# A routed and shared gated MLP on one core: x1 laid out by contraction half, the residual added in place, and offsets for the slots of the gated activations

## The diff under test

`x1`, `x1_hi` and `x1_lo` keep their size, but a pair's region is ordered by contraction half first and by item second. A half of both items is then one run of 512 columns, and one item is two runs of 256. The final addition writes into `x1` in place of `y`, which is gone; the store reads `x1`, and `x1_make` waits for the stores of the pair whose region it takes. `hid_hi` and `hid_lo` grow from 1536 to 1792 columns, and their three slots start at columns 8, 560 and 1144: 32, 192 and 480 bytes modulo 1024.

```diff
--- before.py
+++ after.py
@@ -49,6 +49,8 @@
 
     LAG = 2
     HB = 3
+    HID_AT = (8, 560, 1144)
+    HID_WIDTH = 1792
     RAW = 4
     SPLIT = 4
     AHEAD = 2
@@ -106,8 +108,7 @@
         w_hi, w_lo = sb("w_hi", [P, SPLIT, QW], F32R), sb("w_lo", [P, SPLIT, QW], F32R)
         gelu = sb("gelu", [P, 2, PT])
         hid = sb("hid", [P, 2, PT])
-        hid_hi, hid_lo = sb("hid_hi", [P, HB, PT], F32R), sb("hid_lo", [P, HB, PT], F32R)
-        y = sb("y", [P, KH, PT])
+        hid_hi, hid_lo = sb("hid_hi", [P, HID_WIDTH], F32R), sb("hid_lo", [P, HID_WIDTH], F32R)
 
         def bank(name):
             return ctx.enter_context(nc.psum_tensor(name, [P, PT], F32))
@@ -157,19 +158,22 @@
 
         def x1_item(tile, it, i):
 
-            return tile[:, cols(parity(it) * (ITEMS * IC) + i * IC, IC)]
+            v = tile[:].rearrange("p (n t) -> p n t", t=T)
+            start = parity(it) * (KH * ITEMS) + i
+            if isinstance(start, int):
+                return v[:, start:start + (KH - 1) * ITEMS + 1:ITEMS, :]
+            return v[:, bass.DynSlice(start, KH, ITEMS), :]
 
         def x1_chunk(tile, it, i, k):
 
-            return tile[:, cols(parity(it) * (ITEMS * IC) + i * IC + k * T, T)]
+            return tile[:, cols(parity(it) * (KH * PT) + k * PT + i * T, T)]
 
         def x1_pair(tile, it, k):
 
-            v = tile[:].rearrange("p (n t) -> p n t", t=T)
-            start = parity(it) * (ITEMS * KH) + k
-            if isinstance(start, int):
-                return v[:, start:start + (ITEMS - 1) * KH + 1:KH, :]
-            return v[:, bass.DynSlice(start, ITEMS, KH), :]
+            return tile[:, cols(parity(it) * (KH * PT) + k * PT, PT)]
+
+        def hid_slot(tile, s):
+            return tile[:, HID_AT[s % HB]:HID_AT[s % HB] + PT]
 
         def cols(start, n):
             return slice(start, start + n) if isinstance(start, int) else bass.ds(start, n)
@@ -196,7 +200,7 @@
             def store_y(it):
                 for m in range(KH):
                     sp.wait_ge(y_done, it * KH + (m + 1))
-                    sp.dma_start(outT_v[:, m, cols(it * PT, PT)], y[:, m, :]).then_inc(y_stored[m], 16)
+                    sp.dma_start(outT_v[:, m, cols(it * PT, PT)], x1_pair(x1, it, m)).then_inc(y_stored[m], 16)
 
             def load_pair(it, first=False, last=False):
                 for r in range(ROUTED):
@@ -305,7 +309,7 @@
                     act.wait_ge(hid_done, it * STEPS + (s + 1))
                     if not first or s >= HB:
                         act.wait_ge(down_done, it * STEPS + (s - HB + 1))
-                    nc.scalar.activation(hid_hi[:, s % HB, :], hid[:, s % 2, :], ACT.Copy).then_inc(hid_hi_done, 1)
+                    nc.scalar.activation(hid_slot(hid_hi, s), hid[:, s % 2, :], ACT.Copy).then_inc(hid_hi_done, 1)
                     if not last:
                         for i in range(ITEMS):
                             if s == X_STEP + i:
@@ -416,6 +420,9 @@
             def x1_make(it, i):
 
                 dve.wait_ge(l0_ready, it * ITEMS + (i + 1))
+                if not isinstance(it, int) or it >= 2:
+                    for m in range(KH):
+                        dve.wait_ge(y_stored[m], 16 * (it - 1))
                 for m in range(KH):
                     ins = nc.vector.scalar_tensor_tensor(
                         x1_chunk(x1, it, i, m), l0_ps[i][:, m * T:(m + 1) * T], bias[:, m:m + 1],
@@ -440,11 +447,8 @@
                     dve.wait_ge(out_ready, it * (KH - 1) + (m + 1))
                 else:
                     dve.wait_ge(down_done, it * STEPS + STEPS)
-                if earlier(it):
-                    dve.wait_ge(y_stored[m], 16 * it)
-                nc.vector.tensor_tensor(y[:, m, :].rearrange("p (i t) -> p i t", t=T),
-                                        out_ps[m][:].rearrange("p (i t) -> p i t", t=T), x1_pair(x1, it, m),
-                                        ALU.add).then_inc(y_done, 1)
+                nc.vector.tensor_tensor(x1_pair(x1, it, m), out_ps[m][:], x1_pair(x1, it, m), ALU.add) \
+                  .then_inc(y_done, 1)
 
             def pair(it, first=False, last=False):
                 for s, (is_shared, n) in enumerate(KINDS):
@@ -470,7 +474,7 @@
                     elif not last:
                         quarter_part(it + 1, n + AHEAD - ROUTED)
                     dve.wait_ge(hid_hi_done, it * STEPS + (s + 1))
-                    lo_part(hid_lo[:, s % HB, :], hid[:, s % 2, :], hid_hi[:, s % HB, :]).then_inc(hid_lo_done, 1)
+                    lo_part(hid_slot(hid_lo, s), hid[:, s % 2, :], hid_slot(hid_hi, s)).then_inc(hid_lo_done, 1)
                     if not last:
                         for i in range(ITEMS):
                             if s == X_STEP + i:
@@ -620,9 +624,9 @@
                         pe.wait_ge(y_done, it * KH + (m + 1 - KH))
                     for c in range(parts):
                         w = slice(c * CW + DOWN + m * P, c * CW + DOWN + (m + 1) * P)
-                        h = slice(c * width, (c + 1) * width)
+                        h = slice(HID_AT[s % HB] + c * width, HID_AT[s % HB] + (c + 1) * width)
                         ins = product(out_ps[m][:, at:at + width], (hi[:, w], lo[:, w]),
-                                      (hid_hi[:, s % HB, h], hid_lo[:, s % HB, h]), s == 0,
+                                      (hid_hi[:, h], hid_lo[:, h]), s == 0,
                                       s == STEPS - 1 and c == parts - 1)
                     if m == KH - 1:
                         ins.then_inc(down_done, 1)
```

## The computation

```python
x = x + (x @ W_base.T + b_base + 2.0 * lora(x, cond_8))
# w, sel: the two largest of softmax(cond_8) of each item, normalised
def mlp(x, gate_w, up_w, down_w):      # 256 -> 1024 -> 256
    return (gelu(x @ gate_w) * (x @ up_w)) @ down_w
x = x + sum(w_e * mlp(x, gate[e], up[e], down[e]) for e in sel) + mlp(x, *shared)
```

## Baseline

| | before |
|---|---|
| time, median of 3 runs | 435.54 us (435.39 to 442.0) |
| profiled execution, its span | 433.0 us |
| TensorE matmul busy | 422.3 us (98%), 3054 instructions |
| TensorE weight load busy | 395.0 us (91%) |
| VectorE busy | 282.7 us (65%) |
| ScalarE busy | 230.1 us (53%) |
| granted TensorE clock | 9 tenths or more in all 40 slices |

### One profiled run, no edit

The page is one execution under the profiler, slowest core; times in us unless marked ns, Lnnn a source line. Parts: engine busy times, 40 slices in busy tenths (PEclk is TensorE's granted clock), DMA queues, the critical chain, the costliest instruction groups (busy, mean ns, idle before and its releaser), DMA issues.

```text
span 433.0 us, 8037 instructions
## 1 busy us (share of the span) xinstructions
PE 422.3 (98%) x3054; PEld 395.0 (91%) x3054; DVE 282.7 (65%) x369; ACT 230.1 (53%) x302; POOL 4.9 (1%) x9
## 2 busy tenths in 40 slices
PE   6899999999999999999999999999999999999995
PEld 4899999999999999999999999999999999999995
DVE  6898684876667476576567847477656656665552
ACT  5686574555556445464545645346554544555431
POOL 3100000000000000000000000000000000000000
PEclk9999999999999999999999999999999999999999
DMA  4774442283444344124545323424334444332001
GB/s 156 309 254 164 180 182 88 97 324 117 156 137 152 127 145 147 66 81 148 195 145 173 103 99 110 145 81 145 136 100 149 167 146 147 95 124 74 2 0 50
DMA packets 14077, 58.62 MB, mean 135 GB/s; under 512 B 1377, under 2 KB 3681, under 8 KB 14049
## 3 DMA queue, kind: packets, MB, share of 16 engines
q1 hardware_dynamic: 14048, 58.24, 38.7%
HBM read 56.14 MB, written 2.10 MB: 134 GB/s over the span
## 4 chain that ended last, share of the span: by engine, by line
PE 96%; DVE 1%; DMA 1%; ACT 0%; issue 0%; SPq 0%
PE out_ps L528 10%; PE out_ps L527 10%; PE gate_ps L526 10%; PE out_ps L526 10%; PE gate_ps L527 10%; PE gate_ps L528 10%; PE up_ps L527 10%; PE up_ps L526 10%; PE up_ps L528 10%; PE l_ps L526 1%; PE l_ps L527 1%; PE l_ps L528 1%; DMA x_in<-x 1%; DVE x L420 0%; DVE prob L366 0%
## 5 line engine op out<-in xcount | busy, mean ns | idle before, releaser
L387 DVE TENSOR_TENSOR w_lo<-w_raw,w_hi 128x1536 fp32r<-128x1536 f32 x64 | 112.2, 1753 | 4.8 <-ACT w_hi L289 4.7
L296 ACT ACTIVATE gelu<-gate_ps 128x512 f32<-128x512 f32 x96 | 57.2, 596 | 102.0 <-PE gate_ps L528 102.0
L289 ACT ACTIVATE w_hi<-w_raw 128x1536 fp32r<-128x1536 f32 x64 | 94.7, 1480 | 0.1
L459 DVE SCALAR_TENSOR_TENSOR hid<-gelu,route_w,up_ps 128x512 f32<-128x512 f32 x64 | 47.8, 746 | 71.3 <-PE up_ps L528 45.3
L308 ACT ACTIVATE hid_hi<-hid 128x512 fp32r<-128x512 f32 x96 | 60.6, 631 | 61.4 <-DVE hid L456 43.2
L387 DVE TENSOR_TENSOR hid_lo<-hid,hid_hi 128x512 fp32r<-128x512 f32 x96 | 66.0, 687 | 19.0 <-ACT hid_hi L308 19.0
L528 PE MATMUL out_ps<-hid_hi,w_hi 128*128 128x256 f32 x256 | 72.2, 282 | 0.0
L527 PE MATMUL out_ps<-hid_lo,w_hi 128*128 128x256 f32 x256 | 72.0, 281 | 0.0
L526 PE MATMUL out_ps<-hid_hi,w_lo 128*128 128x256 f32 x256 | 72.0, 281 | 0.0
L526 PE MATMUL gate_ps<-x_hi,w_lo 128*128 128x256 f32 (+1 forms) x256 | 71.4, 279 | 0.1
L527 PE MATMUL gate_ps<-x_lo,w_hi 128*128 128x256 f32 (+1 forms) x256 | 71.1, 278 | 0.0
(11 more groups left out here) (78 smaller groups left out, 616.4 us busy)
## 6 DMA issues: line engine op xcount, KB each, us to landing
w_raw<-experts SPq DMA_DIRECT2D x64, 768.0 KB, 4.4
s_raw<-shared SPq DMA_DIRECT2D x8, 384.0 KB, 3.2
x_in<-x SPq DMA_DIRECT2D x4, 512.0 KB, 4.8
outT<-y SPq DMA_DIRECT2D x8, 256.0 KB, 2.9
small_in<-small SPq DMA_DIRECT2D x1, 293.0 KB, 2.8
base<-base_wT SPq DMA_DIRECT2D x1, 256.0 KB, 4.3
```

The source lines that it names most:

```text
L289: nc.scalar.activation(w_hi[:, r % SPLIT, :], w_raw[:, r % RAW, :], ACT.Copy).then_inc(w_hi_done, 1)
L296: nc.scalar.activation(gelu[:, s % 2, :], gate_ps[s % 2][:], ACT.Gelu_apprx_tanh) \
L387: return nc.vector.tensor_tensor(out, value, hi.bitcast(F32), ALU.subtract)
L459: ins = nc.vector.scalar_tensor_tensor(hid[:, s % 2, :], gelu[:, s % 2, :], w, up_ps[s % 2][:], ALU.mult, ALU.mult)
```

## A guess before measuring

The prediction took TensorE's matmuls, start to start, to bound the kernel. It summed 435.5 - 3.8 - 1.7 = 430.0 us, discounted for doubt on the first term to 430.8 us, with a range of 427.2 to 435.0.

## On the chip

Run time went up by 1.2%.

The changed kernel takes 441.19 us (440.46 to 441.7, 4 runs), the kernel before 436.32 us in the same comparison. The ratio is 1.0125, with a 95% interval from 1.0102 to 1.0147: slower by 1.25%, where I had forecast 430.8 us. The ratio is taken from fast runs alone and leaves out the slow one of 442.0 us among the four before, so it is not 441.19 / 436.32 = 1.011.

The account below looks back on a forecast made before the run.

Parts of the forecast that it names:

- What bounds the kernel: Whole kernel: TensorE sets the time, its matmuls being 96% of the chain; only the distance between matmul starts counts.
- The first term: Routed down products: slots shifted off the weights' offset bring them from 119 to 114 ns, giving back 3.8 us.
- The price of a matmul as its own: The sum: only down products (3.8 us) and shared gate and up products (1.7 us) were given a changed time.
- The distance itself: Routed gate and up products: their x1 operand lies 208 bytes off the weights modulo 1024, at 114 ns each.
- The second term: Shared gate and up products: one run of x1 instead of two, 233 to 228 ns, 1.5 to 1.9 us.
- The way to the other side: Down products: some new offsets collide more with the weight loads than zero does, lengthening them 5 ns, to 437.8 us.

## Afterwards

### Why the prediction was wrong

The main cause of the slowdown is where two of the three slots of the gated activations were put. Slot 0, which the shared down matmuls read, lies 32 bytes past the weights modulo 1024, and slot 2, which those of every second routed step read, 480 bytes. From there the down matmuls leave TensorE in a rhythm of about 118 ns per 256-column matmul. The routed gate and up matmuls behind them, whose own operands did not move modulo 1024, stay in it (117.6 ns in the mean) instead of returning to 113 to 114 ns. That is 1488 x 3.3 ns = 4.9 us, against a growth of 5.1 us of the part behind the start. The numbers that show it: with all slots back at the weights' own offset and the rest of the change kept, that part took 404.6 us, as before the change, and with only slots 0 and 2 moved to 192 bytes 400.9 us, against 409.7 us. The last kernel took 433.8 us in all, the changed one 441.2 us. Slot 0 moved to 192 alone gave 405.8 us for that part, slot 2 alone 408.8 us.

- **What bounds the kernel.** I said that matmul starts alone count and that VectorE, ScalarE, the stores and the new wait lie off the path. This was right: TensorE has 96% of the chain before and after, and has no gap from 25 to 425 us in either.
- **The first term, down matmuls from 119 to 114 ns, 3.8 us.** This step failed. They went from 118.7 to 117.9 ns, 0.6 us. I treated "not at the weights' offset" as one condition, while it matters which other offset it is. With all slots at 192 bytes the down matmuls ran at 113.8 ns, the gain that I had forecast for them; with all at 208 bytes at 118.9 ns, no better than at 0.
- **The price of a matmul as its own.** This is the step that turned the sign. The sum let each kind of matmul have its own duration, and so put nothing down for the routed gate and up matmuls; they took 4.9 us more. It put nothing down for the shared down matmuls either, which took 229.2 ns before and 233.8 after, 0.9 us more. The traces show that a section can hand its rhythm on. In the kernel before, routed gate and up matmuls took 114 ns behind nearly all down sections (59 of 62 sections) but 118 ns in the three right behind the low-rank products, with the same operands. I had this row, and used it only to doubt the first term. It was the sign that gate and up, twice as many matmuls as down, could be lost by what ran ahead of them.
- **The distance itself.** I gave x1's distance from the weights as 208 bytes. It is 192, because in this program every tile starts at a multiple of 32 bytes. Slot 1 of the change is at exactly that distance. Its down matmuls ran at 114 ns in the three steps behind the linear layer, and at 118 ns in the others: with slot 0 at 192 bytes too they ran at 114 ns there, with slot 2 still at 480.
- **The second term, shared gate and up matmuls from 233 to 228 ns, 1.7 us.** It failed too: they went from 233.3 to 232.9 ns, 0.2 us. With the x1 layout and the residual in place and the slots where they had been, these matmuls took 233.3 ns in one run of 512 columns, as in two. The 229 ns of the shared down matmuls belong to their distance of 0: moved to 32, 192 or 208 bytes they took 233 to 235 ns. I had compared two groups that differed in two things and gave the difference to the wrong one.
- **The way to the other side.** I named new offsets that disturb more than zero does, at 437.8 us, but priced them on the down matmuls. The loss came on gate and up instead, and the down matmuls even gained a little.

By the Trainium skill, TensorE: Matmul & The Clock Gate, section "Step-by-step: what each phase is for", the two operands have a read port each, and "Loading the next tile's weights doesn't steal SBUF read bandwidth from the running matmul". Who takes from that sentence that the place of one operand against the other is free would expect the slots' places to change nothing; here they changed the same matmuls' stretch from 400.9 to 409.7 us, and the measurement decides. The runs show that the slots' places matter, not through which part of the memory or the array, nor whether the weight loads are what they disturb. By the same page, section "Back-to-back issue gap", 256 columns need 262 cycles in isolation, which at 2.4 GHz makes an estimate of 109 ns; the best rhythm in these traces is 113 ns.

The start, where the clock differed, adds 1.1 us to the difference of the two profiled executions, and nothing shows that to be the change's doing. The profiled run of the changed kernel had 3.4 us at 1.2 GHz, behind a wait of TensorE of 2.5 us (the kernel before had one of 3.0 us there and kept its clock), and reached the first shared down product at 24.48 us instead of 23.41 us. Twenty other runs of the kernel before show the same lottery: 434.2 and 434.3 us where the granted clock was 0.999 or more, 436.0 to 437.6 us where it was 0.990 to 0.992.

Open: why 0, 32, 208 and 480 bytes disturb and 192 does not. At 0 and 208 the down matmuls are themselves slow (119 ns), but the gate and up matmuls behind them are back at 113 to 114 ns within five; with slots at 32 or 480 the routed ones stay at 118 ns. The five are the distances that were tried, and in this kernel 192 is also the distance of x1, so "good in itself" and "the same for all operands" were not told apart. Nor did a run move the weights: that the distance from them counts, and not the slot's place by itself, has only the low-rank products for it, which ran at 120 ns at distance 0 though their moving operand starts where x1 does modulo 1024. Open too is why half of the runs with the x1 layout and the residual in place alone lay 4 to 5 us higher.

### What to carry to other kernels

Where TensorE has no gap and the full clock, compare the distance from start to start of equal matmuls in different places of the same trace. If it differs with the same operands, what ran just ahead of them matters, and a change to one kind of matmul has to be priced on its neighbours too. Moving an operand by some bytes costs no time by itself; try the distance that the best section already has, from the real addresses with their rounding, for all, rather than a different one for each. Here that was the best of six placements, though only 0.4% faster than the kernel before. Before crediting a difference between two groups to one property, look for the second in which they differ.

### What the runs showed of the hardware that I had not expected

- Equal 256-column fp32r matmuls, weights loaded for each, settle at 113 to 114 or at about 118 ns from start to start. Routed gate and up matmuls with the same operands fell back from 120 to 113 ns within five matmuls behind down matmuls at distance 0 or 208, and stayed at 118 ns for all 24 behind those at 480 or behind the low-rank products.
- Moving the down matmuls' moving operand by 16 bytes, from 192 to 208 bytes past the weights modulo 1024, took them from 113.8 to 118.9 ns.
- For 512 columns the order is another one: 229.2 ns at distance 0, 232.7 ns at 192, 234.6 ns at 208 (shared down matmuls).
- One run of 512 columns or two of 256 made no difference: 233.3 ns both.
- With the slots' offsets and the old x1 layout, TensorE stood 2.0 us at the loop's return with nothing to wait for, and the clock fell to 1.2 GHz for 3.4 us behind it. Why only that program did so is not known.
